# Where the first scores of the next head group, the transposed maxima and the values' products stand on TensorE in a sandwich layer of attention and experts

## The chip, the cores and the metric

The kernel runs as one program on all 8 cores of one Trainium2 chip. Each core computes the output of 256 tokens by itself; nothing is exchanged. A core has five engines with instruction queues of their own: TensorE (PE; its weight loads are PEld), VectorE (DVE), ScalarE (ACT), GpSimd (POOL) and SyncE (SP), the last for transfers here. They meet only at semaphores. The metric is the device time of the slowest core in microseconds; lower is better.

## The reference

Two batches of 1024 tokens of width 128. Each half of the layer is `x + layernorm(f(layernorm(x)))`. In the first, f is causal attention with 16 heads of 64 that share one set of keys, which are the values too, and a null key:

```python
kv = concatenate([null_kv, x @ Wkv]); q = (x @ Wq) * scale
sim = einsum('bhid,bjd->bhij', q, kv)
sim = where(causal_mask, mask_value, sim)
attn = softmax(sim)
out = einsum('bhij,bjd->bhid', attn, kv) ; return out @ Wout
```

In the second, f is a mixture of 8 experts (2 for each token, by a softmax gate) and one shared expert, each a swiglu.

## The kernel before

Attention runs over four **quads** of four heads. For each quad (q = 0 to 3) TensorE has these kinds of work, each of which the profile shows under a line of its own:

- `maximum_unit` (L795): 14 units in a quad, each a block of scores from which VectorE takes row maxima (`maxima`: L1194 with a mask, L1198 without). They are made one quad ahead. A unit goes to one of MB = 3 banks of `misc`, in turn, and so waits until the bank's use three earlier has been read (`take`).
- `turn_maxima` (L803): once VectorE has reduced all 14 units, their maxima are transposed. VectorE then multiplies them into rows of `q_hi` (`spread_rows`, L1219, two halves). Those rows subtract the maximum inside the scores' second product.
- `score(s)`: the scores of one **step** s, that is of some blocks of keys. Its high product (L838) needs the queries alone. Its low product (L842) also needs the spread rows. In the first step of a quad all high products come ahead of the low ones. ScalarE exponentiates a step's scores (L663, L670).
- `weigh(s)` (L894, the edge's part L901): the values' products with the exponentials of step s.
- `denominators(q - 1)` (L809): the sums of the quad before, which GpSimd has added up (L420, L514). VectorE inverts them (L1227 to L1243).
- `queries(q + 2)` (L780): split by ScalarE (L580) and VectorE (`low_queries`, L1183). A bank of `misc` holds them until then.

Quads 1 and 2, the middle ones, have five steps (positions 0 to 4), quads 0 and 3 six. Steps 0 to 5 are quad 0's, 6 to 10 quad 1's, 11 to 15 quad 2's, and 16 (`LQ`) is quad 3's first. Nothing is scheduled: the order on each engine is that of the code. Two tables set it on TensorE. `FILL` says which units, queries, transposed maxima and denominators stand at a position. `WEIGH_AT` says whose values' products do in quads 1 and 2. Each engine is a strict queue, so a wait of one TensorE instruction holds all behind it. On VectorE, the work of a quad stands in the order of `FILL`, with the denominators (in quad 0 the queries) last; once, at quad 1's start, two reductions (L1320, L1322) of `wout_sb` and `x_sb` stand ahead of the units.

GpSimd's sums (`add_up`) are made in place in `psums`, so they can't start before `weigh` of the quad's first step has read it:

```python
eng.wait_ge(probs_ready, s + 1)
eng.wait_ge(av_done, first_tile_of(s) + 1)
```

Of the kernel before, what the change touches and what calls it, by code (L numbers as in the profile page):

```python
# [61 lines left out]
def sandwich_layer(nc, x_own, x_keys, wq, wide_f, wide_b, wout, w_up, sw2, w2, select, out):  # L62
# [11 lines left out]
    QUADS = HEADS // QH  # L74
# [27 lines left out]
    steps, place, start = [], [], []  # L102
# [8 lines left out]
    S, NPB, QB = len(steps), 3, 3  # L111
    start.append(S)

    LQ = start[QUADS - 1]
    WEIGH_AT = [(0,), (), (1, 2), (), (3, 4)]
    BLOCK_STEPS = 2

    def total(parts):
# [33 lines left out]
    for g in range(KB):  # L152
        seen = P * (g + 1) + 2
        n = -(-seen // CH)
# [12 lines left out]

    WARM = (16, 3, 3, 8)
    WARM_LOADED, WARM_UNITS = (0, 4, 8), (4, 7, 8)
    FILL = {0: ["max"] * 4, 1: ["max"] * 4 + ["q"], 2: ["max"] * 5, 3: ["max", "den", "mt"], 4: []}  # L170

    def fill_of(q):
        if q == QUADS - 1:
# [37 lines left out]
    with ExitStack() as ctx:  # L211
# [545 lines left out]
        def _(pe):  # L757
# [52 lines left out]
                                   start=True, stop=True, skip_group_check=True)  # L810
                mm.then_inc(den_filled, 1)

            def score(s):
                q, parts = steps[s]
                par, pos = q % 2, place[s]
                if pos == 0:
# [29 lines left out]
                if pos == 0 or s in (BLOCK_STEPS, LQ + BLOCK_STEPS):  # L846

                    for part in made:
                        high(*part)
                    if q == 0:  # L850
                        pe.wait_ge(kv_low, 1 if pos == 0 else 2)
                    else:
                        pe.wait_ge(q_moved[q - 1], 16)
                    for part in made:

                        pe.wait_ge(rows_ready, 2 * q + (2 if part[2].stop > COLS // 2 else 1))
                        mm = low(*part)
                else:
                    if pos == 1:
                        pe.wait_ge(rows_ready, 2 * q + (2 if second else 1))  # L860
                    for part in made:
                        high(*part)
                        mm = low(*part)
# [163 lines left out]

            for s, (q, _) in enumerate(steps):
                pos, last = place[s], s == start[q + 1] - 1
                if last:  # L1030

                    make(q, pos, slice(None))
                if s + 1 < S and s + 1 >= BLOCK_STEPS:
                    score(s + 1)
                if not last:
                    make(q, pos, slice(0, 2))
                for n in WEIGH_AT[pos] if 0 < q < QUADS - 1 else (pos,):
                    if BLOCK_STEPS <= start[q] + n < S - 1:
                        weigh(start[q] + n)
                if not last:  # L1040
                    make(q, pos, slice(2, None))
                if s == LQ + BLOCK_STEPS:
                    denominators_of_block(0).then_inc(den_filled, 1)

# [467 lines left out]
```

## Time and profile before

| | |
|---|---|
| median of 3 runs | 125.98 us (125.81 to 125.98) |
| the profiled execution's own time | 125.95 us |
| its span, first to last instruction, slowest core | 124.2 us |
| the other cores' spans | 122.7 to 124.1 us |
| TensorE busy, of the span | 116.0 us, 93% |
| VectorE busy | 90.8 us, 73% |
| GpSimd busy | 80.0 us, 64% |
| ScalarE busy | 77.4 us, 62% |

Busy time counts an instruction from start to end, and matmuls overlap in the pipeline, so the distance from one start to the next says more than the busy share. The profiled execution's time is 1.75 us above its span; that part lies around the program.

### The profile page before, as it was taken

The numbers are of one execution on the slowest core, as the hardware profiler recorded it, in microseconds if no ns is written. First come the engines' busy times: TensorE is split into PE (matmuls) and PEld (weight loads), VectorE is DVE, ScalarE is ACT, GpSimd is POOL, SyncE is SP. The second block draws the span as 40 slices with busy tenths as digits, with TensorE's granted clock in tenths as the row PEclk, the third lists the DMA queues.
The fourth block names the chain that finished last, engine by engine and source line by source line (L and its number), as shares of the span: only waits on it lengthen the run. The fifth ranks groups of instructions, "written<-read, shape, count | busy, mean of one in ns | idle before, by whom it ended". The sixth has DMA issues, their size and how long they took to land.

```text
span 124.2 us, 2357 instructions; the slowest of 8 cores (122.7 to 124.2 us)
## 1 busy us (share of the span) xinstructions
PE 116.0 (93%) x795; PEld 83.2 (67%) x795; DVE 90.8 (73%) x251; ACT 77.4 (62%) x166; POOL 80.0 (64%) x82
## 2 busy tenths in 40 slices
PE   6998999999999999999999999999899999999960
PEld 2345667676846666276564566788499999988940
DVE  5586498887869668755757994685558498999923
ACT  4047895838498573059564633275857999965681
POOL 7012980698999999945899257087270899957700
PEclk9999999999999999999999999999999999999997
DMA  3899999147122250400000000000000000000001
GB/s 86 182 241 304 236 339 360 70 123 186 24 39 90 35 176 0 87 0 5 0 0 0 0 0 5 3 0 0 0 5 0 0 0 0 5 3 0 0 0 42
DMA packets 4463, 8.21 MB, mean 66 GB/s; under 512 B 412, under 2 KB 3676, under 8 KB 4324
## 3 DMA queue, kind: packets, MB, share of 16 engines
q1 hardware_dynamic: 4452, 8.07, 24.1%
q8 instruction: 6, 0.10, 0.4%
q14 instruction: 5, 0.04, 0.1%
HBM read 7.15 MB, written 0.13 MB: 59 GB/s over the span
## 4 chain that ended last, share of the span: by engine, by line
PE 70%; POOL 12%; issue 6%; DVE 5%; ACT 4%; POOLq 1%; DVEq 0%
PE o_ps L894 12%; POOL probs L546 12%; PE misc L795 10%; PE misc L951 8%; PE scores L842 8%; PE scores L838 7%; PE scores L1104 4%; PE misc L894 3%; PE misc L809 2%; PE misc L780 2%; PE scores L951 2%; DVE q_hi L1219 2%; PE misc L942 2%; PE scores L866 2%; PE misc L803 1%
## 5 line engine op out<-in xcount | busy, mean ns | idle before, releaser
L420 POOL TENSOR_TENSOR psums<-psums,probs 128x512 f32<-128x512 f32 (+6 forms) x27 | 30.0, 1110 | 9.2 <-issue 3.4
L670 ACT ACTIVATE probs<-scores 128x512 f32<-128x512 f32 (+3 forms) x20 | 15.3, 768 | 14.7 <-PE scores L866 7.3
L546 POOL TENSOR_TENSOR probs<-probs,comb_wide 128x256 f32<-128x256 f32 x22 | 18.5, 876 | 6.6 <-ACT comb_wide L741 4.5
L1194 DVE CUSTOM_DVE_ANT_0 misc<-misc,wideb_sb 128x258 f32<-128x258 f32 (+2 forms) x32 | 14.6, 471 | 8.0 <-PE misc L795 7.9
L481 POOL TENSOR_TENSOR wu_lo<-wu_raw,wu_hi 128x752 fp32r<-128x752 f32 x8 | 14.3, 1796 | 3.4 <-ACT wu_hi L585 3.4
L838 PE MATMUL scores<-q_split,keys_both 128*128 128x512 f32 (+3 forms) x48 | 15.9, 363 | 0.0
L1410 DVE TENSOR_TENSOR q_split<-probs,q_hi 128x256 fp32r<-128x256 f32 (+1 forms) x24 | 14.9, 644 | 1.2 <-ACT q_hi L729 1.2
L842 PE MATMUL scores<-q_hi,keys_both 128*128 128x512 f32 (+3 forms) x48 | 15.1, 353 | 0.7 <-DVE q_hi L1219 0.6
L1198 DVE TENSOR_REDUCE m_part<-misc 128x1 f32<-128x384 f32 (+2 forms) x24 | 12.9, 552 | 0.8 <-PE misc L795 0.7
L795 PE MATMUL misc<-keys_both,q_split 128*128 128x258 f32 (+5 forms) x42 | 11.6, 362 | 0.6 <-DVE m_part L1194 0.6
L894 PE MATMUL o_ps<-probs,v_sb 128*64 128x256 f32 (+6 forms) x108 | 12.0, 352 | 0.0
L729 ACT ACTIVATE q_hi<-probs 128x256 fp32r<-128x256 f32 (+1 forms) x24 | 9.6, 418 | 3.0 <-POOL probs L546 3.0
L842 PEld LDWEIGHTS scores<-q_hi,keys_both 128*128 128x128 f32 x48 | 8.9, 188 | 3.0 <-issue 1.6
L663 ACT ACTIVATE psums<-scores 128x512 f32<-128x512 f32 (+1 forms) x6 | 4.4, 742 | 10.3 <-PE scores L866 6.4
L951 PE MATMUL misc<-key_scale 128*128 128x512 bf16 x31 | 9.9, 491 | 1.0 <-POOL eps_sb L470 1.0
L1104 PE MATMUL scores<-xo_hi,wu_hi 128*128 128x256 f32 (+1 forms) x46 | 9.7, 291 | 0.8 <-DVE probs L1404 0.4
L1404 DVE TENSOR_TENSOR probs<-xk_sb,scores 128x256 f32<-128x256 f32 (+1 forms) x23 | 9.2, 411 | 1.4 <-ACT xk_sb L718 1.4
L838 PEld LDWEIGHTS scores<-q_split,keys_both 128*128 128x128 f32 x48 | 8.6, 188 | 2.0 <-issue 0.8
L894 PEld LDWEIGHTS o_ps<-probs,v_sb 128*64 128x64 f32 x108 | 6.5, 136 | 4.7 <-issue 2.9
L795 PEld LDWEIGHTS misc<-keys_both,q_split 128*128 128x128 f32 x42 | 6.6, 189 | 4.3 <-issue 2.4
L718 ACT ACTIVATE xk_sb<-scores 128x256 f32<-128x256 f32 (+1 forms) x23 | 8.6, 381 | 1.1 <-DVE probs L1404 0.8
L1104 PE MATMUL scores<-xo_hi,wu_lo 128*128 128x256 f32 (+1 forms) x46 | 9.1, 279 | 0.0
(195 smaller groups left out, 262.0 us busy)
## 6 DMA issues: line engine op xcount, KB each, us to landing
wu_raw<-w_up SPq DMA_DIRECT2D x8, 376.0 KB, 6.3
down_w<-w SPq DMA_DIRECT2D x1, 1408.0 KB, 13.2
q_hi<-q_split SPq DMA_DIRECT2D x3, 256.0 KB, 5.2
wout_sb<-wout SPq DMA_DIRECT2D x1, 512.0 KB, 8.9
heads_out<-select SPq DMA_DIRECT2D x1, 504.0 KB
psums<-wq SPq DMA_DIRECT2D x1, 384.0 KB, 6.6
xk_sb<-x_keys SPq DMA_DIRECT2D x2, 128.0 KB, 2.8
xk_sb<-x_keys SPq DMA_DIRECT2D x1, 256.0 KB, 4.9
```

Source lines behind the costliest of these rows:

```text
L420: eng.tensor_tensor(acc, acc, probs[:, step_no[s] % NPB, off:off + w], ALU.add).then_inc(summed, 1)
L481: pool.tensor_tensor(wu_lo[:, :, chunk(c)], wu_raw[:, c % NRAW, :, :], wu_hi[:, :, chunk(c)].bitcast(F32), ALU.subtract).then_inc(up_low, 1)
L546: pool.tensor_tensor(hidden[0:rows, i % NH, :], hidden[0:rows, i % NH, :], comb_wide[0:rows, gate, :], ALU.mult).then_inc(scaled, 1)
L670: done = act.activation(probs[:, step_no[s] % NPB, 0:total(parts) - first], step_cols(s)[:, first:total(parts)], ACT.Exp)
L795: mm = pe.matmul(bank[:, 0:n], queries_now[:, g * P:(g + 1) * P], k_hi[:, c0:c0 + n], start=True, stop=True)
L838: pe.matmul(dst, k_hi[:, kb * P:(kb + 1) * P], q_split[:, q % QB, cols], start=first, stop=False, skip_group_check=True)
L842: return pe.matmul(dst, k_lo[:, kb * P:(kb + 1) * P], q_hi[:, par, cols], start=False, stop=True, skip_group_check=True)
L894: mm = pe.matmul(bank[odd * DH:(odd + 1) * DH, dst], v_sb[:, kb, :], parity_of(src, odd), start=kb == 0 and (t0 == 0 or q == QUADS - 1), s ...
L951: pe.matmul(bank.rearrange("p (j n) -> p j n", j=CH // P), some, some.unsqueeze(1).broadcast_to([P, CH // P, P]), start=True, stop=True, s ...
L1104: mm = pe.matmul(up_bank(i)[0:rows, m, :], weights[:, m, c0:c0 + rows], tokens[:], start=m == 0 and weights is wu_hi and tokens is xo_hi, ...
L1194: dve.tensor_tensor_reduce(out=bank, in0=bank, in1=maskn[:, 3 * P + 2 - n:], scale=1.0, scalar=LOWEST, op0=ALU.add, op1=ALU.max, accum_out ...
L1410: dve.tensor_tensor(hidden_lo[0:rows, i % NHS, :], hidden[0:rows, i % NH, :], hidden_hi[0:rows, i % NHS, :].bitcast(F32), ALU.subtract).th ...
```

## The change

Two tables and the order of the last position of a quad change. Nothing is added or removed: each matmul, reduction and transfer stands in both programs.

```diff
-    WEIGH_AT = [(0,), (), (1, 2), (), (3, 4)]
+    WEIGH_AT = [(), (0, 1), (), (2, 3), (4,)]
...
-    FILL = {0: ["max"] * 4, 1: ["max"] * 4 + ["q"], 2: ["max"] * 5, 3: ["max", "den", "mt"], 4: []}
+    FILL = {0: ["max"] * 4, 1: ["max"] * 4 + ["q"], 2: ["max"] * 4, 3: ["max"] * 2, 4: ["mt", "den"]}
...
-            def score(s):
+            def score(s, meanwhile=None):
...
                     for part in made:
                         high(*part)
+                    if meanwhile:
+                        meanwhile()
...
             for s, (q, _) in enumerate(steps):
                 pos, last = place[s], s == start[q + 1] - 1
-                if last:
-
+                ahead = 2
+
+                def weigh_steps():
+                    for n in WEIGH_AT[pos] if 0 < q < QUADS - 1 else (pos,):
+                        if BLOCK_STEPS <= start[q] + n < S - 1:
+                            weigh(start[q] + n)
+
+                if last and q == 0:
                     make(q, pos, slice(None))
-                if s + 1 < S and s + 1 >= BLOCK_STEPS:
-                    score(s + 1)
-                if not last:
-                    make(q, pos, slice(0, 2))
-                for n in WEIGH_AT[pos] if 0 < q < QUADS - 1 else (pos,):
-                    if BLOCK_STEPS <= start[q] + n < S - 1:
-                        weigh(start[q] + n)
-                if not last:
-                    make(q, pos, slice(2, None))
+                    score(s + 1, weigh_steps)
+                elif last and q < QUADS - 1:
+                    score(s + 1, lambda: make(q, pos, slice(None)))
+                    weigh_steps()
+                elif not last:
+                    if s + 1 >= BLOCK_STEPS:
+                        score(s + 1)
+                    make(q, pos, slice(0, ahead))
+                    weigh_steps()
+                    make(q, pos, slice(ahead, None))
```

The first place is TensorE from quad 0 into quad 1, which begins at the low products (L842). Before:

```order
L803 MATMUL misc<-wide_sb,m_all 8x128 [waits unit_max,m_ready]
L838 MATMUL scores<-q_split,keys_both 128x512 [waits probs_ready,q_low]
L838 MATMUL scores<-q_split,keys_both 128x512
L842 MATMUL scores<-q_hi,keys_both 128x512 [waits rows_ready,q_moved1]
L842 MATMUL scores<-q_hi,keys_both 128x512 [waits rows_ready]
L866 MATMUL scores<-wideb_sb 128x128
L894 MATMUL o_ps<-probs,v_sb 64x192 [waits probs_ready]
```

And of the change:

```order
L803 MATMUL misc<-wide_sb,m_all 8x128 [waits unit_max,m_ready]
L838 MATMUL scores<-q_split,keys_both 128x512 [waits probs_ready,q_low]
L838 MATMUL scores<-q_split,keys_both 128x512
L896 MATMUL o_ps<-probs,v_sb 64x192 [waits probs_ready]
L896 MATMUL o_ps<-probs,v_sb 64x192
...
L842 MATMUL scores<-q_hi,keys_both 128x512 [waits rows_ready,q_moved1]
L842 MATMUL scores<-q_hi,keys_both 128x512 [waits rows_ready]
```

The values' products of quad 0's last step stand between the high and the low products now. (The file is two lines longer from here: L896 is L894 of before.)

The second place is TensorE at quad 1's positions 1 and 2, from the last two units of position 1 on. Before:

```order
L780 MATMUL misc<-early 128x256 x5
...
L795 MATMUL misc<-keys_both,q_split 128x386 [waits unit_max]
L795 MATMUL misc<-keys_both,q_split 128x512 [waits unit_max]
L894 MATMUL o_ps<-probs,v_sb 64x448 [waits probs_ready]
...
L795 MATMUL misc<-keys_both,q_split 128x386 [waits q_low]
```

And of the change:

```order
L896 MATMUL o_ps<-psums,v_sb 64x512 [waits o_copied,probs_ready]
...
L896 MATMUL o_ps<-probs,v_sb 64x448 [waits probs_ready]
...
L780 MATMUL misc<-early 128x256 x5
...
L795 MATMUL misc<-keys_both,q_split 128x386 [waits unit_max]
L795 MATMUL misc<-keys_both,q_split 128x512 [waits unit_max]
L795 MATMUL misc<-keys_both,q_split 128x386 [waits q_low]
L795 MATMUL misc<-keys_both,q_split 128x384 [waits unit_max]
```

The values' products of steps 0 and 1 stand at position 1, ahead of the queries, and none stand at position 2: its four units follow each other, the third in the bank that held the queries.

The third place is TensorE from quad 1 into quad 2. Before:

```order
L795 MATMUL misc<-keys_both,q_split 128x258 [waits unit_max]
L809 MATMUL misc<-psums,key_scale 64x512 [waits unit_max,sums_ready]
L809 MATMUL misc<-psums,key_scale 64x512
L803 MATMUL misc<-wide_sb,m_all 8x128 [waits unit_max,m_ready]
L838 MATMUL scores<-q_split,keys_both 128x512 [waits probs_ready,q_low]
...
L842 MATMUL scores<-q_hi,keys_both 128x512 [waits rows_ready,q_moved2]
```

And of the change:

```order
L896 MATMUL o_ps<-probs,v_sb 64x320 [waits probs_ready]
...
L838 MATMUL scores<-q_split,keys_both 128x512 [waits probs_ready,q_low]
L838 MATMUL scores<-q_split,keys_both 128x512
L803 MATMUL misc<-wide_sb,m_all 8x128 [waits unit_max,m_ready]
L809 MATMUL misc<-psums,key_scale 64x512 [waits unit_max,sums_ready]
L809 MATMUL misc<-psums,key_scale 64x512
L842 MATMUL scores<-q_hi,keys_both 128x512 [waits rows_ready,q_moved2]
```

The high products stand ahead of the transposed maxima, and the denominators between these and the low products. The values' products of steps 2 and 3 stand ahead of all that, and those of step 4 alone behind it. The order on VectorE, ScalarE, GpSimd and SyncE is the same in both programs.

## Rows read from the trace of the kernel before

**Rows 1.** The page: the chain that ended last, by engine.

```profile
PE 70%; POOL 12%; issue 6%; DVE 5%; ACT 4%; POOLq 1%; DVEq 0%
```

**Rows 2.** A stretch: length; TensorE, its loads, DVE, ACT, POOL busy; granted clock; DMA share.

```profile
84.00:90.00 6.00, 5.45 (x36) 3.77 (x36) 3.25 (x12) 4.29 (x15) 2.84 (x2) 1.00 0.00 0
```

**Rows 3.** What TensorE waited for, 30 to 75 us: total, times, longest.

```profile
PE scores L842 <- DVE q_hi L1219: 0.6, 3, 0.2
PE misc L795 <- DVE m_part L1194: 0.6, 2, 0.3
```

**Rows 4.** Timeline of TensorE, quads 0 to 3: start, duration, what, idle before.

```profile
34.83 0.39 PE L803 MATMUL misc<-wide_sb,m_all 128*8 128x128 f32 x2
35.14 0.74 PE L838 MATMUL scores<-q_split,keys_both 128*128 128x512 f32 x2
36.08 1.01 PE L842 MATMUL scores<-q_hi,keys_both 128*128 128x512 f32 x2 [0.20 <-DVE q_hi L1219]
...
37.09 0.66 PE L894 MATMUL o_ps<-probs,v_sb 128*64 128x192 f32 x8
...
37.90 0.50 PE L838 MATMUL scores<-q_split,keys_both 128*128 128x512 f32 x1
...
39.10 0.47 PE L795 MATMUL misc<-keys_both,q_split 128*128 128x130 f32 x2
39.50 1.08 PE L894 MATMUL o_ps<-psums,v_sb 128*64 128x512 f32 x4
...
42.89 0.44 PE L795 MATMUL misc<-keys_both,q_split 128*128 128x384 f32 x1 [0.29 <-DVE m_part L1194]
...
44.12 0.40 PE L838 MATMUL scores<-q_split,keys_both 128*128 128x512 f32 x1
...
45.26 0.66 PE L795 MATMUL misc<-keys_both,q_split 128*128 128x386 f32 x2
45.85 1.95 PE L894 MATMUL o_ps<-probs,v_sb 128*64 128x448 f32 x16
47.73 0.80 PE L795 MATMUL misc<-keys_both,q_split 128*128 128x386 f32 x3
```

**Rows 5.** The same from quad 1 into quad 2, and quad 2's denominators.

```profile
49.47 1.08 PE L809 MATMUL misc<-psums,key_scale 128*64 128x512 f32 x4
50.48 0.39 PE L803 MATMUL misc<-wide_sb,m_all 128*8 128x128 f32 x2
50.79 0.73 PE L838 MATMUL scores<-q_split,keys_both 128*128 128x512 f32 x2
51.73 1.01 PE L842 MATMUL scores<-q_hi,keys_both 128*128 128x512 f32 x2 [0.21 <-DVE q_hi L1219]
...
70.41 1.08 PE L809 MATMUL misc<-psums,key_scale 128*64 128x512 f32 x4
```

**Rows 6.** Timeline of VectorE, same columns, quads 0 and 1.

```profile
35.25 1.29 DVE L1219 TENSOR_TENSOR q_hi<-misc,wide_sb 8x512 fp32r<-8x512 f32 x2 [1.13 <-PE misc L803]
...
38.02 1.22 DVE L1320 TENSOR_REDUCE w_sum<-wout_sb 128x8 f32<-128x1024 f32 x1
...
39.73 0.30 DVE L1194 CUSTOM_DVE_ANT_0 misc<-misc,wideb_sb 128x130 f32<-128x130 f32 x1
...
44.95 1.41 DVE L1183 TENSOR_TENSOR q_split<-misc,q_split 64x512 fp32r<-64x512 f32 x2 [0.89 <-ACT q_split L580]
46.39 0.57 DVE L1194 CUSTOM_DVE_ANT_0 misc<-misc,wideb_sb 128x386 f32<-128x386 f32 x1
...
54.01 0.69 DVE L1243 TENSOR_TENSOR heads_out<-o_sb,inv 128x512 f32<-128x512 f32 x1
```

**Rows 7.** Timeline of GpSimd, same columns, quad 2's sums.

```profile
57.24 2.66 POOL L420 TENSOR_TENSOR psums<-psums,probs 128x896 f32<-128x896 f32 x2 [3.16 <-ACT probs L670]
...
67.05 0.26 POOL L514 TENSOR_TENSOR psums<-psums,probs_edge 8x32 f32<-8x32 f32 x1
```

**Rows 8.** The chain in order of time: what one product of 512 columns moves it by.

```profile
48.53 0.23 PE scores L838
```

## The prediction, made before the changed kernel ran

> **What bounds the kernel now.** I read the chain that ended last first: 70% of it is TensorE, 12% GpSimd and 5% VectorE [rows 1]. Then TensorE's waits between 30 and 75 us, the stretch that the change touches. There are only two kinds: three waits for the spread rows and two for a unit's maxima, together 1.2 us [rows 3]. Then TensorE's timeline, for where they lie. So through quads 0 to 3 TensorE sets the pace, the matmuls are the same in both programs, and what the change is worth is the difference between the holds that it removes and those that it makes. VectorE's timeline tells how late each thing is that TensorE would wait for, and GpSimd's how late the sums are.
>
> **How long a hold is.** The idle time that the profile lists understates a hold, since the modelled end of a matmul covers its pipeline. A product of 512 columns lasts 0.39 us [rows 4] but moves the chain by 0.23 [rows 8], so 0.16 has to be added. The wait at 36.08 us, listed as 0.20, is then 0.36. The second low product behind it waits again, for the second half of the rows: the two last 1.01 where the two high ones, which wait for nothing, last 0.74 [rows 4], another 0.27. Into quad 2 it is the same: 51.73 us, 0.21 listed, 1.01 for the pair [rows 5]. Into quad 3 only the first half is needed; the third of the three waits is as long as the others [rows 3], 0.36. Sum over the three entries: 0.63 + 0.63 + 0.36 = 1.6 us. The other hold is the unit at 42.89, the fourth in a row on three banks: 0.29 is listed, about 0.40 with the tail of a shorter matmul, and it comes twice [rows 3], so 0.8 us. All holds before: 2.4 us.
>
> **What the change takes away.** Call the start of the transposed maxima M. The first low product starts at M + 1.25 (34.83 to 36.08, 50.48 to 51.73) and the second, by VectorE's two halves of 0.65 each (1.29 for both, from M + 0.42) [rows 6] and the same 0.14 after them, at M + 1.77. Into quad 1 TensorE now has 0.31 for the transpose, 0.6 for the high products and 0.8 for the values' products of step 5 (37.09 to 37.90 [rows 4]) in between, 1.7 in all and more with the changes of kind: both waits vanish, 0.63 gained. Into quads 2 and 3 it has the transpose and the denominators, 0.31 + 1.01 (49.47 to 50.48 [rows 5]) = 1.32. That covers the first wait, and leaves 0.2 of the second's into quad 2. Denominators can't have been the cover before: they stood ahead of the transpose. There they hid VectorE's last units; now values' products of two steps (1.88, 45.85 to 47.73 [rows 4]) and the high products do, longer than the denominators. So the transpose isn't held. Of the 0.8 for the fourth unit in a row at position 1 all is gained, since the values' products of steps 0 and 1 now stand after two units. Everything the change removes: 2.4 - 0.2 = 2.2 us.
>
> **What it adds.** The values' products also covered VectorE at two places where they no longer stand. I price each by VectorE's rows.
>
> 1. Quad 1, position 0. After M VectorE spreads the rows, splits queries, and reduces `wout_sb` and `x_sb` before it can take a unit: the first unit starts at 39.73 and is read at 40.03 [rows 6], which is M + 5.2, and none of it depends on the order of TensorE. Before, TensorE reached unit 0 at 39.10 [rows 4] and then had 1.0 us of values' products (39.50 to the next start, 0.07 less than it lasts) after unit 1, so that unit 3, which takes unit 0's bank, found it free. Now unit 0 comes 0.63 and a change of kind earlier, at about 38.4, and units 1, 2 and 3 follow at once (three larger units last 0.80 at 47.73, 0.64 without the tail [rows 4]): unit 3 would start at 38.9 and is held until 40.1. **1.2 us.**
> 2. Quad 1, position 2. The third unit takes the bank of the queries, which VectorE releases at 44.95 + 1.41 = 46.36 [rows 6], 2.24 after the scores at 44.12 [rows 4] that follow the queries. Before, values' products of 1.88 stood there. Now it is reached after the scores (1.14) and two units (0.5), 1.65 after: held 0.65. The fourth needs the first unit's maxima, which VectorE begins only at 46.39, 0.57 long [rows 6]: ready 0.6 after the queries' release where TensorE needs 0.2, held 0.45. **1.1 us.**
> 3. Quad 2, position 0. VectorE inverts denominators until 54.01 + 0.69 = 54.70 [rows 6], M + 4.2. TensorE reaches unit 0 at M + 1.77 + 0.5 (the second low product and the mask) + 0.8 (values' products of one step, as at 37.09) + 1.2 (scores, 37.90 to 39.10 [rows 4]) = M + 4.3, so VectorE is just free; unit 0 is read 0.7 later, and unit 3 is reached after 0.5. **0.2 us.**
> 4. Quad 2, position 2, no queries: the fourth unit waits for the first alone. That one lasts 0.42 on TensorE and 0.57 and the read-out on VectorE, some 1.1 after its start, where three units need 0.65. **0.45 us.**
>
> Holds made: 1.2 + 1.1 + 0.2 + 0.45 = 3.0, against 2.2 removed: **+0.8 us**. Behind quad 3's start both programs are the same and the chain runs through TensorE to 84 us, then through the norms, the gate and GpSimd, each begun by the one before. So 0.8 arrives whole: 125.95 + 0.8 = 126.75, I say 126.8. The profiled execution stands 0.03 below the median, which I don't correct.
>
> **What rests on cover.** GpSimd's sums of a quad now start behind the values' products of step 0, which end some 1.9 us after the scores of position 1 instead of ahead of them, about 2.9 us later than before in quad 2 (57.24 [rows 7] becomes 60.1). The seven sums follow each other and the last piece ends at 67.31 [rows 7], then 70.2. Quad 2's denominators, the first to want them, come at 70.41 before [rows 5] and at about 71.2 now. It costs nothing, with 1.0 to spare; without that cover each further 0.1 us of GpSimd would be one of the kernel. Exponentials keep their distance: a buffer of `probs` is wanted by ScalarE at least two steps after the products that free it. The queries' transfers are issued and landed some steps ahead as before. The misc bank of the denominators is wanted by unit 2 of the next quad, 3 us after VectorE's first transposition.
>
> **Rivals.**
> - *Faster: VectorE is not behind.* Both terms under 1 and 2 rest on VectorE's row being fixed to M. If it reached the units earlier (a reduction begun sooner, units taken at less than their 0.5 to 0.6 each), only the removed 2.2 would count: 123.8 at most; with term 1 alone left, 125.0. For it: the three entries surely gain, and the holds of before are small on the profile. Against: no row on VectorE between 35.25 and 39.73 waits for TensorE's later work. It decides from the point where the four terms make less than 2.2. Chance 0.1.
> - *No change.* The terms make 2.2 to 2.45, for which term 1 or 2 must be a half of what I say; TensorE might lose less around a change of kind, since the products now stand in fewer, longer groups. 125.7 to 126.2. Chance 0.13.
> - *GpSimd becomes the bound.* If the sums run 1.5 us longer than I think, the denominators of quad 2 hold TensorE by 0.4 and more: 127.2 to 127.8. For it: the seven sums follow each other with hardly a gap from 57.24 to 67.31 [rows 7], so nothing of a later start is caught up. Against: 1.0 us of slack. Chance 0.1.
> - *TensorE's clock.* With a hold of 1.2 us the engine may be granted 1.2 instead of 2.4 GHz. The trace had a granted clock of 1.00, the higher level, between 84 and 90 us, where TensorE was busy 5.45 of 6 us [rows 2]. At the lower level the 0.23 of a product is 0.46, and a position of 3 us would cost 3 more: 129.5. Chance 0.03. The Trainium skill ("TensorE: Matmul & The Clock Gate", Part 1: The HAM clock gate) states that the throttled state is the default and activity releases it. By that rule more idle time speaks against the change, beyond the sum; the trace with 1.00 through 0.55 us of idle time agrees that so little doesn't do it, and shows no hold like term 1's.
>
> **Numbers.** Forecast 126.8, chance 0.64, itself from 126.4 to 127.2. The range from 126.0 to 127.4 leaves out the faster rival, half of no change and half of the slow ones, 0.2 together. About 0.2% (0.25 us) can't be told from no change: faster 0.1, same 0.13, slower 0.77.
>
> **What would show it.** The waits for L1219 gone into quads 1 and 3, and 0.1 to 0.2 left into quad 2, on a second low product. A wait of more than 1 us before a unit of 256 columns shortly ahead of 40.1 us, with VectorE's first unit at 39.7 still. A wait for the split queries (L1183's successor) at about 47.5. Two to four waits for `m_part`, over 2 us in total, in the place of two. Quad 2's denominators at 71.2 instead of 70.4. I am wrong if the unit at position 0 doesn't wait, if VectorE's rows slide forward with TensorE's, or if the denominators of quad 2 wait for GpSimd.

## The result, and the profile after

The change made the kernel slower, by about twice as much as forecast:

| | median | lowest to highest | runs |
|---|---|---|---|
| before | 125.93 us | 125.81 to 125.98 | 4 |
| after | 127.61 us | 127.47 to 128.09 | 4 |

The ratio is 1.0141, with a 95% interval from 1.0118 to 1.0164: +1.7 us where +0.8 was forecast, and outside the stated range. The profiled execution took 127.67 us with a span of 125.9 (before 125.95 and 124.2). Now and then an execution, of any of these kernels, runs nearly 10% longer with cores at a lower granted clock, and those are left out of every time given here.

In after's trace the lines of the file stand up to nine further down: L1203 is L1194 of before, L1252 is L1243, L944 is L942.

In the page of after, the chain that ended last has changed hands (compare [rows 1]):

```profile
PE 59%; DVE 15%; POOL 12%; issue 7%; ACT 5%; POOLq 1%; DVEq 0%
```

VectorE had 5% of it and has 15%. What TensorE waits for between 30 and 80 us (total, times, longest) tells where:

```profile
PE misc L795 <- DVE m_part L1203: 2.1, 4, 1.1
PE misc L944 <- DVE heads_out L1252: 0.8, 1, 0.8
PE misc L795 <- DVE q_split L1192: 0.5, 1, 0.5
```

Of [rows 3] nothing is left: no wait for spread rows, and the four waits for maxima are others. The second row was in nobody's sum: L944, the first output projection, waits for normalised heads. TensorE's timeline of after shows the places (start, duration, what, idle before):

```profile
36.66 0.74 PE L842 MATMUL scores<-q_hi,keys_both 128*128 128x512 f32 x2
...
40.19 0.38 PE L795 MATMUL misc<-keys_both,q_split 128*128 128x256 f32 x1 [1.09 <-DVE m_part L1203]
...
47.18 0.44 PE L795 MATMUL misc<-keys_both,q_split 128*128 128x386 f32 x1 [0.52 <-DVE q_split L1192]
47.88 0.44 PE L795 MATMUL misc<-keys_both,q_split 128*128 128x384 f32 x1 [0.27 <-DVE m_part L1203]
...
51.98 0.39 PE L803 MATMUL misc<-wide_sb,m_all 128*8 128x128 f32 x2
...
53.31 0.95 PE L842 MATMUL scores<-q_hi,keys_both 128*128 128x512 f32 x2
...
57.31 0.39 PE L795 MATMUL misc<-keys_both,q_split 128*128 128x256 f32 x1 [0.42 <-DVE m_part L1203]
...
63.59 0.44 PE L795 MATMUL misc<-keys_both,q_split 128*128 128x384 f32 x1 [0.31 <-DVE m_part L1203]
...
67.69 0.39 PE L803 MATMUL misc<-wide_sb,m_all 128*8 128x128 f32 x2
...
71.30 1.08 PE L809 MATMUL misc<-psums,key_scale 128*64 128x512 f32 x4
...
78.54 1.58 PE L944 MATMUL misc<-wout_sb,heads_out 128*128 128x128 f32 x12 [0.79 <-DVE heads_out L1252]
```

The pair of low products into quad 1 lasts 0.74 like a pair that waits for nothing, where it lasted 1.01 [rows 4]; into quad 2 it lasts 0.95, so the 0.2 that was to be left is there, inside the group. The five listed holds of the walk sum to 2.61, and by the tail that the walk added (up to 0.16 for each) to at most 3.4, against 3.0. Quad 2's denominators start at 71.30, where they started at 70.41 [rows 5]: **+0.89**, forecast about 71.2. Up to here the sum of the walk holds.

The clock did not fall, though a hold as long as term 1's was one of the rivals' conditions: between 39 and 41 us TensorE was busy for 0.91 of 2 us and the granted clock was 1.00, as it was from 30 to 90 us.

Behind this point TensorE's matmuls are the same in both programs. Yet the projection stood at 76.78 before and stands at 78.54 now, +1.76. The other 0.87 comes between the two, and the wait in front of it lists 0.79. VectorE's timelines show who is late. Before, in the same columns:

```profile
66.45 1.29 DVE L1219 TENSOR_TENSOR q_hi<-misc,wide_sb 8x512 fp32r<-8x512 f32 x2 [0.57 <-PE misc L803]
...
69.56 0.69 DVE L1243 TENSOR_TENSOR heads_out<-o_sb,inv 128x512 f32<-128x512 f32 x1
...
71.31 0.42 DVE L1256 SCALAR_TENSOR_TENSOR x_rest<-x_sum,x_sb 128x256 f32<-128x256 f32 x1
71.76 0.23 DVE L1362 TENSOR_SCALAR take_mean<-wide_sb 128x128 f32<-128x128 f32 x1
72.02 0.72 DVE L1227 STREAM_TRANSPOSE den_t<-misc 128x512 f32<-128x512 f32 x1
...
73.81 0.79 DVE L1243 TENSOR_TENSOR heads_out<-o_sb,inv 128x512 f32<-128x512 f32 x1
```

And after:

```profile
68.11 1.29 DVE L1228 TENSOR_TENSOR q_hi<-misc,wide_sb 8x512 fp32r<-8x512 f32 x2 [1.81 <-PE misc L803]
...
71.22 1.37 DVE L1252 TENSOR_TENSOR heads_out<-o_sb,inv 128x512 f32<-128x512 f32 x1
...
73.65 1.23 DVE L1265 SCALAR_TENSOR_TENSOR x_rest<-x_sum,x_sb 128x256 f32<-128x256 f32 x1
74.91 0.37 DVE L1371 TENSOR_SCALAR take_mean<-wide_sb 128x128 f32<-128x128 f32 x1
75.31 0.72 DVE L1236 STREAM_TRANSPOSE den_t<-misc 128x512 f32<-128x512 f32 x1
...
77.10 1.30 DVE L1252 TENSOR_TENSOR heads_out<-o_sb,inv 128x512 f32<-128x512 f32 x1
```

VectorE enters quad 3 at 68.11 instead of 66.45, 1.66 later. It goes by the transposed maxima, and these moved by as much (66.03 before, 67.69 now), further than TensorE as a whole. Counted over the quad, the values' products of one more step (half of 65.15 to 67.02, 0.94) and the high products (0.67) now stand ahead of them, and the denominators (1.0) went behind, 0.6 together. Then it falls back further: the first `heads_out` takes 0.68 longer, `x_rest` 0.81, `take_mean` 0.14, the second `heads_out` 0.51, 2.14 in all. The second `heads_out` ended at 74.60 and ends at 78.40, 3.80 later. It had had 2.18 to spare (76.78 less 74.60). So the hold is 3.80 - 2.18 - 0.89 = 0.73, and 0.79 is listed. With the 0.14 from the end of `heads_out` to the start of the projection it is the 0.87.

GpSimd's timeline of after shows what stands beside the stretched operations:

```profile
70.03 0.26 POOL L514 TENSOR_TENSOR psums<-psums,probs_edge 8x32 f32<-8x32 f32 x1
70.26 1.79 POOL L481 TENSOR_TENSOR wu_lo<-wu_raw,wu_hi 128x752 fp32r<-128x752 f32 x1
73.40 1.80 POOL L420 TENSOR_TENSOR psums<-psums,probs 128x384 f32<-128x384 f32 x2 [1.35 <-issue]
...
76.06 1.79 POOL L481 TENSOR_TENSOR wu_lo<-wu_raw,wu_hi 128x752 fp32r<-128x752 f32 x1
```

The split L481 ends at 72.05 and `heads_out` at 72.59; the other ends at 77.85 and `heads_out` at 78.40: each time 0.54 or 0.55 behind, somewhat less than the 0.69 of a `heads_out` that meets nobody. The time in the row of VectorE is waiting, and it shows in the duration, not as idle time. Before, the same split ran from 67.27 to 69.07, while VectorE transposed, and was over at 69.56. It was GpSimd that slid onto VectorE: the split comes 2.99 later than before, since the sums ahead of it start behind the values' products, and `heads_out` only 1.66 later. The section on the cores says that the engines meet only at semaphores; these two don't: the duration of VectorE's instruction depends on what GpSimd runs beside it. The Trainium skill ("SBUF — State Buffer", section "Who interferes with whom") states that a VectorE instruction with two SBUF inputs contends with a GpSimd instruction that reads SBUF, and that the order of issue decides which one blocks. These rows agree; one run below does not.

GpSimd's sums themselves end at 70.29 where 70.2 was forecast, and the denominators don't wait.

### The profile page after: what moved, and what is told of

Read it like the earlier page. It is cut to its first block, busy times and chain, and to the rows that moved or that the text cites. A ratio compares the mean times of both kernels' runs of the same rounds, so it can differ in the third digit from the quotient of the medians.

```text
span 125.9 us, 2357 instructions; the slowest of 8 cores (124.5 to 125.9 us)
## 1 busy us (share of the span) xinstructions
PE 115.7 (92%) x795; PEld 83.1 (66%) x795; DVE 92.9 (74%) x251; ACT 76.7 (61%) x166; POOL 79.9 (63%) x82
## 4 chain that ended last, share of the span: by engine, by line
PE 59%; DVE 15%; POOL 12%; issue 7%; ACT 5%; POOLq 1%; DVEq 0%
POOL probs L546 11%; PE o_ps L896 10%; PE misc L795 9%; PE misc L953 8%; PE scores L838 6%; PE scores L842 5%; PE scores L1113 4%; DVE q_split L1192 2%; DVE heads_out L1252 2%; PE scores L953 2%; PE misc L896 2%; PE misc L780 2%; PE misc L944 2%; DVE misc L1203 1%; PE misc L803 1%
## 5 line engine op out<-in xcount | busy, mean ns | idle before, releaser
L1203 DVE CUSTOM_DVE_ANT_0 misc<-misc,wideb_sb 128x258 f32<-128x258 f32 (+2 forms) x32 | 14.5, 472 | 6.6 <-PE misc L795 6.5
L481 POOL TENSOR_TENSOR wu_lo<-wu_raw,wu_hi 128x752 fp32r<-128x752 f32 x8 | 14.3, 1788 | 3.4 <-ACT wu_hi L585 3.4
L842 PE MATMUL scores<-q_hi,keys_both 128*128 128x512 f32 (+3 forms) x48 | 14.9, 353 | 0.0
L896 PE MATMUL o_ps<-probs,v_sb 128*64 128x256 f32 (+6 forms) x108 | 12.4, 351 | 0.0
L953 PE MATMUL misc<-key_scale 128*128 128x512 bf16 x31 | 10.0, 493 | 1.0 <-POOL eps_sb L470 1.0
L896 PEld LDWEIGHTS o_ps<-probs,v_sb 128*64 128x64 f32 x108 | 6.7, 136 | 5.8 <-issue 4.2
L842 PEld LDWEIGHTS scores<-q_hi,keys_both 128*128 128x128 f32 x48 | 8.8, 188 | 2.6 <-issue 1.6
L1228 DVE TENSOR_TENSOR q_hi<-misc,wide_sb 8x512 fp32r<-8x512 f32 x8 | 5.3, 685 | 5.2 <-PE misc L803 5.2
```

Of the source, the lines that this page charges most:

```text
L481: pool.tensor_tensor(wu_lo[:, :, chunk(c)], wu_raw[:, c % NRAW, :, :], wu_hi[:, :, chunk(c)].bitcast(F32), ALU.subtract).then_inc(up_low, 1)
L842: return pe.matmul(dst, k_lo[:, kb * P:(kb + 1) * P], q_hi[:, par, cols], start=False, stop=True, skip_group_check=True)
L896: mm = pe.matmul(bank[odd * DH:(odd + 1) * DH, dst], v_sb[:, kb, :], parity_of(src, odd), start=kb == 0 and (t0 == 0 or q == QUADS - 1), s ...
L953: pe.matmul(bank.rearrange("p (j n) -> p j n", j=CH // P), some, some.unsqueeze(1).broadcast_to([P, CH // P, P]), start=True, stop=True, s ...
L1203: dve.tensor_tensor_reduce(out=bank, in0=bank, in1=maskn[:, 3 * P + 2 - n:], scale=1.0, scalar=LOWEST, op0=ALU.add, op1=ALU.max, accum_out ...
```

## The experiments

Each was compared with runs of the kernel before on its own chip; their medians were 125.93 to 125.98. Diffs are against after unless said.

### Is it VectorE's lateness in quad 3?

**Small work of VectorE out of the way.** `x_rest` and `take_mean` stand behind the second `heads_out`.

```diff
-            link(without_mean(x_rest[:], x_sb[:], x_sum[:], TB))
-            link(dve.tensor_scalar(take_mean[:], ident, -1.0 / D, None, ALU.add))
             normalize_quad(QUADS - 2)
+            link(without_mean(x_rest[:], x_sb[:], x_sum[:], TB))
+            link(dve.tensor_scalar(take_mean[:], ident, -1.0 / D, None, ALU.add))
```

> The changed kernel with two small VectorE operations (the residual without its mean, 1.23 us in its trace, and the matrix that takes the mean, 0.37) moved behind the inversion of quad 2's denominators. Theory (the part that I missed): TensorE reaches the projection at 77.7 us and is held until VectorE's normalised heads of quad 2, done at 78.4; without these two operations ahead they are done near 76.9, the hold of 0.8 goes, 126.8. Rival (the missing 0.8 is lost in TensorE's own rows or in a slower core, and the heads are only the last of several late things): 127.6, no change.

127.00 us, ratio 1.0079 (1.0061 to 1.0097): 0.6 of the 1.7 is gone. The projection no longer waits (TensorE's timeline):

```profile
77.69 1.60 PE L944 MATMUL misc<-wout_sb,heads_out 128*128 128x128 f32 x12
```

That is 0.91 behind before's 76.78, as the denominators are: with this one cover restored the walk's +0.89 arrives at the projection. So the half of the loss that the forecast missed is this hold. The time is +1.0 by the ratio, from 0.8 to 1.2, which the walk's 0.9 lies within. The profile places a small rest behind the projection: `x_rest`, now beside GpSimd's split of chunk 7, takes 2.00, and VectorE's last sum ends at 82.35, where before's 81.24 and the 0.91 would give 82.15.

**GpSimd's split out of VectorE's way.** The split of chunk 6 stands behind the sums of quad 3's first steps, next to that of chunk 7.

```diff
-            for c in range(LOW_FIRST + len(LOW_ON_POOL), NCHUNK - 1):
+            for c in range(LOW_FIRST + len(LOW_ON_POOL), NCHUNK):
                 low_experts(c)
-            low_experts(NCHUNK - 1)
```

(The loop now stands where the single call stood.)

> The changed kernel with GpSimd's split of weight chunk 6 moved behind its sums of quad 3's first two steps; VectorE's order is untouched. Theory (a VectorE operation with two inputs in SBUF waits until GpSimd's running instruction ends): the normalised heads at 71.2 last 0.69 instead of 1.37, the residual 0.42 instead of 1.23 because it comes ahead of the sums, the heads of quad 2 are done by 76.7, TensorE isn't held: 126.8. Rival (these operations are long for another reason, such as their operands' place): their durations stay, 127.6.

127.80 us, ratio 1.0144 (1.0126 to 1.0162): no gain. VectorE's timeline says why:

```profile
71.18 0.69 DVE L1250 TENSOR_TENSOR heads_out<-o_sb,inv 128x512 f32<-128x512 f32 x1
...
72.92 0.42 DVE L1263 SCALAR_TENSOR_TENSOR x_rest<-x_sum,x_sb 128x256 f32<-128x256 f32 x1
73.37 1.07 DVE L1369 TENSOR_SCALAR take_mean<-wide_sb 128x128 f32<-128x128 f32 x1
...
76.27 1.84 DVE L1250 TENSOR_TENSOR heads_out<-o_sb,inv 128x512 f32<-128x512 f32 x1
```

With GpSimd idle the first two are back at 0.69 and 0.42, to the hundredth those of before: their stretch was GpSimd's. But `take_mean` now meets the sums (1.07 for 0.23), and the second `heads_out` the two splits, 75.76 to 79.75. It ends at 78.11 and the projection still waits 0.56. The wait was moved, not removed. The 0.23 that the projection gained was lost behind it: VectorE's five sums, beside the second split and that of `down_w`, take 5.10 (3.38 in after), and TensorE waits another 0.2 for `den_t`.

**Shorter instructions on GpSimd.** If VectorE waits for one instruction, four of a quarter each should cut the wait.

```diff
-                pool.tensor_tensor(wu_lo[:, :, chunk(c)], wu_raw[:, c % NRAW, :, :],
-                                   wu_hi[:, :, chunk(c)].bitcast(F32), ALU.subtract).then_inc(up_low, 1)
+                for part in range(4):
+                    a, b = c * CW + part * CW // 4, c * CW + (part + 1) * CW // 4
+                    done = pool.tensor_tensor(wu_lo[:, :, a:b], wu_raw[:, c % NRAW, :, a - c * CW:b - c * CW],
+                                              wu_hi[:, :, a:b].bitcast(F32), ALU.subtract)
+                done.then_inc(up_low, 1)
```

> The changed kernel with GpSimd's split of each weight chunk (one instruction of 1.79 us) issued as four of a quarter of the columns. Theory (VectorE's operation with two SBUF inputs waits for the end of the GpSimd instruction that runs, not of its work): the normalised heads at 71.2 last at most 0.69 + 0.45 in place of 1.37, those at 77.1 likewise, the hold at the projection shrinks to 0.2 or less, 126.9 to 127.1. Rival (the two share bandwidth evenly for as long as both have work): durations as before the split, 127.6.

128.27 us, ratio 1.0184 (1.0165 to 1.0203): slower still. VectorE's and then GpSimd's timeline:

```profile
55.42 2.32 DVE L1255 TENSOR_TENSOR heads_out<-o_sb,inv 128x512 f32<-128x512 f32 x1
...
71.97 1.79 DVE L1255 TENSOR_TENSOR heads_out<-o_sb,inv 128x512 f32<-128x512 f32 x1
...
78.25 0.69 DVE L1255 TENSOR_TENSOR heads_out<-o_sb,inv 128x512 f32<-128x512 f32 x1
```

```profile
70.98 2.22 POOL L483 TENSOR_TENSOR wu_lo<-wu_raw,wu_hi 128x188 fp32r<-128x188 f32 x4
...
77.21 3.17 POOL L483 TENSOR_TENSOR wu_lo<-wu_raw,wu_hi 128x188 fp32r<-128x188 f32 x4
```

The four follow each other every 0.55, so `heads_out`, ready at 71.97, had ends at about 72.1 and 72.6 to get in at, and got in only behind the last, at 73.20 (it ends at 73.76). The expectation was wrong. Six us later it went the other way: VectorE ran in 0.69 and GpSimd's four took 0.95 longer. In the run above VectorE got in between two splits. So the order of issue doesn't tell here, other than in the Trainium skill's sentence above: by it `heads_out` would have got in at 72.1. What decides which one yields between instructions that follow without a gap I can't say; short ones didn't help.

The loss itself lies earlier. The edit splits every chunk, and at quad 2's start `heads_out`, ready at 55.42, waited for the last of four GpSimd instructions that ended at 57.19: 2.32, where it took 1.48 in after. The unit that waits behind it, term 3's, is held 1.26 instead of 0.42, while the projection's wait is shorter (0.60).

**Both splits held back** until the second `heads_out` is done: no split of a chunk beside either.

```diff
+            pool.wait_ge(o_done, QUADS - 1)
+            for c in range(LOW_FIRST + len(LOW_ON_POOL), NCHUNK):
                 low_experts(c)
```

(As in the second experiment, and with the wait.)

> The changed kernel with GpSimd's chunks 6 and 7 behind its sums and waiting for the normalised heads of quad 2, so that no chunk runs while VectorE makes either heads; VectorE's order is untouched. Theory (the lag at the projection is nothing but VectorE's two-input operations waiting while GpSimd runs, seen to last through four chunks in a row when these were split): both heads last 0.7 to 0.8, the projection isn't held, 127.0 as with VectorE's two operations moved. Rival (the chunks come too late for what follows them, or the heads stay long): 127.6 or more.

135.42 us, ratio 1.0752 (1.0733 to 1.077), a bad miss. Its first half came out: both `heads_out` take 0.69 and the projection doesn't wait, though VectorE enters quad 3 as late as in after. So the lateness alone doesn't make the hold; it takes the stretch too. But the splits run into VectorE's own share of quad 3's sums (VectorE's, then GpSimd's timeline):

```profile
76.51 0.69 DVE L1251 TENSOR_TENSOR heads_out<-o_sb,inv 128x512 f32<-128x512 f32 x1
77.40 10.45 DVE L420 TENSOR_TENSOR psums<-psums,probs 128x512 f32<-128x512 f32 x5 [0.19 <-ACT probs L669]
```

```profile
77.28 3.99 POOL L481 TENSOR_TENSOR wu_lo<-wu_raw,wu_hi 128x752 fp32r<-128x752 f32 x2 [1.24 <-DVE heads_out L1251]
82.38 2.44 POOL L531 TENSOR_TENSOR early<-down_w,early 128x1024 fp32r<-128x1024 f32 x1 [1.10 <-PE scores L873]
```

Five sums take 10.45; in after three take 2.23 and two 1.15. TensorE then waits 5.26 for `den_t`, and the granted clock falls to 0.50, between 86 and 95 us. The loss is the two together.

### The terms of the walk

**Term 1 by itself.** The reductions L1329 and L1331 stand behind the sixth unit of quad 1, not ahead of the first.

```diff
-                if q == 1:
-                    dve.wait_ge(wout_loaded, 16)
-                    link(dve.tensor_reduce(w_sum[:], wout_sb[:], AX_X, ALU.add))
...
+                        if q == 1 and i == 5:
+                            dve.wait_ge(wout_loaded, 16)
+                            link(dve.tensor_reduce(w_sum[:], wout_sb[:], AX_X, ALU.add))
...
```

> The changed kernel with the two reductions of wout_sb and x_sb (1.22 and 0.42 us) taken from the head of quad 1 on VectorE and put behind its sixth unit, into VectorE's idle 1.46 us there. Theory (unit 3 of quad 1 is held 1.2 us because VectorE's first unit comes so late): that hold falls to about 0, all behind it moves up by 1.2, 126.4. Rival (the hold reappears at the next units, since VectorE has the same work to do): 127.3 to 127.6.

126.75 us, ratio 1.0061 (1.0043 to 1.0079): 0.86 gained. TensorE's timeline:

```profile
39.00 0.39 PE L795 MATMUL misc<-keys_both,q_split 128*128 128x256 f32 x1 [0.15 <-DVE m_part L1203]
...
77.36 1.58 PE L944 MATMUL misc<-wout_sb,heads_out 128*128 128x128 f32 x12 [0.80 <-DVE heads_out L1252]
```

The hold of 1.09 is 0.15, and 0.86 of the 0.94 arrives. It arrives because VectorE slides forward with TensorE; the projection still waits 0.80. My expectation, 126.4, had all of the 1.2 arrive.

**Both edits**, this and the first.

> The changed kernel with both edits on VectorE: the two reductions behind quad 1's sixth unit, and the residual and the mean's matrix behind quad 2's heads. Theory (two separate holds, at unit 3 and at the projection): the two gains add, 127.6 - 0.9 - 0.6 = 126.1. Rival (they cover the same lag of VectorE): 126.7.

131.19 us, ratio 1.0413 (1.0393 to 1.0434). The projection's hold is gone, and a larger one came (VectorE's, then GpSimd's timeline):

```profile
79.05 4.83 DVE L420 TENSOR_TENSOR psums<-psums,probs 128x512 f32<-128x512 f32 x4 [0.50 <-DVE psums L420]
```

```profile
81.25 2.35 POOL L532 TENSOR_TENSOR early<-down_w,early 128x1024 fp32r<-128x1024 f32 x1 [3.96 <-PE scores L874]
```

In after VectorE's last sum ended at 82.98 and GpSimd's split of `down_w` began at 83.03. Here GpSimd comes at 81.25, its start given by TensorE's scores, while VectorE is still at its sums; the last ends 0.28 behind that split. TensorE waits 2.42 for `den_t`. With the first edit alone the five sums ended at 82.35 and the split began at 82.21, so the last sum was just in ahead of it. Two good edits together crossed an edge that neither showed alone. The granted clock fell too (the stretch's busy times, and the clock ahead of the DMA share):

```profile
78.00:90.00 12.00, 9.58 (x76) 7.92 (x75) 8.65 (x15) 4.04 (x11) 4.84 (x2) 0.81 0.00 1
```

In after the same stretch has 1.00 with TensorE busy for 11.24 of 12 us. The rows tell the two apart. TensorE stood idle from 81.9 to 84.4 us. From 86 to 92 us it was busy without a gap, and the granted clock was 0.50. The 16 matmuls of the projection into `scores` take 3.62, and 1.95 in after. From L925 to the first L953 TensorE needs 7.13 us (84.38 to 91.51) and in after 4.32 (83.58 to 87.90): 2.8 are the clock's, beside the 2.4 of the hold. Less the 1.8 by which the projection comes earlier (76.74 against 78.54) that makes 3.4 of the 3.6 by which this kernel is slower than after. Core 4 of the same execution has the same hold of 2.4, its clock stayed at 1.00 from 84 to 90 us, and its span is 126.5 us, where the slowest core's is 129.5. So such a hold alone doesn't settle that the clock falls, and what does is open.

### The parts of the change

**The order without the new `WEIGH_AT`**, and **the new `WEIGH_AT` in the old order** (against before). "The order" is here the new order at a quad's end together with the new `FILL`; no run takes these two apart.

```diff
-    WEIGH_AT = [(), (0, 1), (), (2, 3), (4,)]
+    WEIGH_AT = [(0,), (), (1, 2), (), (3, 4)]
```

> The changed kernel with WEIGH_AT of before: high products ahead of the transpose and denominators behind it, but the values' products back at positions 0, 2 and 4. Theory (the loss is the cover that moved, the order at a quad's end is a gain): the holds at unit 3 of position 0, at the queries' bank and at position 2 are gone, the one at position 1's fourth unit is back (0.4 twice), the transpose may be held some 0.3 because fewer products stand ahead of it: about 125.2, faster than before. Rival (the order at the end is worth nothing because VectorE's next late thing takes its place): 125.9 or more.

```diff
-    WEIGH_AT = [(0,), (), (1, 2), (), (3, 4)]
+    WEIGH_AT = [(), (0, 1), (), (2, 3), (4,)]
```

> The kernel before with the new WEIGH_AT alone; its FILL and its order at a quad's end stay. Theory (the cover that moved costs, and the order at the end earns only what offsets part of it): the waits for the spread rows stay (1.6 us), unit 3 of quad 1 is held about 0.5, position 2 with its five units in a row 1.5 and 0.9, and the projection waits for VectorE's heads again: some 3 us over the kernel before, 129. Rival (the order at the end is without effect in either company): as the change, 127.6.

The order alone: 126.06 us, 1.001 (1.0 to 1.0019), no change where I had expected a gain. The waits, 30 to 78 us:

```profile
PE misc L803 <- DVE m_all L1214: 1.4, 2, 0.7
PE misc L795 <- DVE m_part L1203: 0.6, 2, 0.3
...
```

The three waits for spread rows have become two for the maxima ahead of the transposition: no products of the quad's last steps stand ahead of it here, and the cover is gone. The table alone: 129.32 us, 1.0267 (1.0223 to 1.0312), the four runs in two groups at 128.8 and 129.8. It leaves the three waits for spread rows and brings those of terms 2 and 4 (0.49, 0.26, 0.31), term 1's at 0.39 in place of 1.09, a new one of 0.16 for position 2's fifth unit, none for term 3, and the one at the projection (0.60). On the slowest core something else comes in (TensorE's timeline, core 3, where L894 takes 1.95 for the same 16 matmuls in after):

```profile
50.28 2.90 PE L894 MATMUL o_ps<-probs,v_sb 128*64 128x384 f32 x16
```

Between 49 and 52 us its granted clock was 0.50. On core 1 it stayed at 1.00, and from quad 0's transposed maxima to those of quad 1 that core needs 17.73 us (34.55 to 52.28) and core 3 19.43 (33.67 to 53.10). So 1.7 us of this core's time are the clock's, though both cores list the same waits. In each of the four executions the slowest core has the same mean clock, 0.987. At a clock of 1.00 throughout the projection stands 44.24 behind quad 0's transposed maxima (core 1), 43.67 in after and 41.95 in before. There the table costs 2.3 in the old order and the new order takes 0.6 of it off; the rest of the 1.7 between 129.32 and 127.61 goes with the clock, which fell on the slowest core with the old order and not with the new one. Either way the table is the loss.

**Cover kept, the last steps apart** and **one step at each position**:

```diff
-    WEIGH_AT = [(), (0, 1), (), (2, 3), (4,)]
+    WEIGH_AT = [(0,), (), (1, 2), (3,), (4,)]
```

> The changed kernel with WEIGH_AT = [(0,), (), (1, 2), (3,), (4,)]: cover at positions 0 and 2 as before, one step's products ahead of the high products so that the transpose isn't held as in the run with the order alone, one behind the low ones. Theory: the holds left are the one of position 1 (0.4 twice), 0.2 to 0.4 for the copied heads at quad 1's position 0, 0.2 for the second low product; one more change of kind in each middle quad costs 0.5 together: about 125.3. Rival (what is won is given back at the projection, since VectorE starts later): 126 to 126.4.

```diff
-    WEIGH_AT = [(), (0, 1), (), (2, 3), (4,)]
+    WEIGH_AT = [(0,), (1,), (2,), (3,), (4,)]
```

> The changed kernel with one step's products at each position, WEIGH_AT = [(0,), (1,), (2,), (3,), (4,)]. Theory: position 1's fourth unit is covered too (0.8 less than the run beside it), and two more changes of kind in each middle quad than before cost 1.0 together: 125.1 to 125.5. Rival (VectorE is the bound over the whole quad, so cover anywhere only moves its lag): equal to the run beside it or slower, 125.6 to 126.4.

The first: 125.86 us, 0.9994 (0.9978 to 1.001). It gives back its gain, as the rival had it, at the projection (0.54) and at the fourth unit of position 1. The second: **125.29 us**, 0.995 (0.9935 to 0.9965). TensorE's waits, 30 to 78 us:

```profile
PE misc L944 <- DVE heads_out L1252: 0.5, 1, 0.5
PE o_ps L896 <- ACT o_sb L602: 0.2, 1, 0.2
```

Every hold of the walk is gone, those of before and those of the change. With the values' products of step 0 back at position 0, GpSimd's split ends at 68.53, ahead of the first `heads_out` (69.47), which takes 0.69; the second still meets the next split (1.84). The same table in the old order (against before):

> The kernel before with WEIGH_AT = [(0,), (1,), (2,), (3,), (4,)] alone, its FILL and its order at a quad's end as they were. Theory (the new order is worth the waits for the spread rows once one step's products stand ahead of the transpose): those waits stay, 1.6 us more than in the run with one step at each position, its 0.7 at the projection less, 126.2. Rival (the even spread alone makes the gain): 125.3.

126.39 us, 1.0038 (1.0025 to 1.005). It has the three waits for spread rows (0.6 listed) and the same 0.5 at the projection. Between these two the order is worth 1.1 us. My terms for it, 1.6 less 0.2, are not all that differs: with the old `FILL` a fifth unit at position 2 waits 0.16, and with the new order the values' products wait 0.24 for the copied heads (`o_sb`).

**One step at each position, with VectorE's small work moved** (the diffs of this pair and of the first experiment together):

> The changed kernel with one step's products at each position, and the residual and the mean's matrix behind quad 2's heads on VectorE. Theory: what was left in the run with one step at each position was a hold of 0.7 at the projection (0.55 listed); it goes, 125.3 - 0.7 = 124.6. Rival (GpSimd's chunk 7 holds VectorE's heads anyway): 125.0 to 125.3.

**124.70 us** (124.53 to 124.79), ratio 0.9901 (0.9885 to 0.9917): faster than both kernels. Of TensorE's waits between 30 and 80 us the one of 0.2 for `o_sb` is left, and no other.

VectorE's timeline shows the second `heads_out` ahead of GpSimd's split, with `x_rest` and `take_mean` carrying the stretch where nobody waits for them:

```profile
72.55 0.75 DVE L1252 TENSOR_TENSOR heads_out<-o_sb,inv 128x512 f32<-128x512 f32 x1
73.22 0.96 DVE L1265 SCALAR_TENSOR_TENSOR x_rest<-x_sum,x_sb 128x256 f32<-128x256 f32 x1
74.21 1.69 DVE L1373 TENSOR_SCALAR take_mean<-wide_sb 128x128 f32<-128x128 f32 x1
```

## Where the prediction failed, and what of it held

**The sign and its mechanism held.** The change moved cover away from VectorE's late places and lost more than it gained at the entries. What the walk claimed up to quad 2's denominators, +0.8, measured +0.89. That the two are so close is in part luck. By the transposed maxima (50.48 and 66.03 before, 51.98 and 67.69 after), less the 0.6 of work that now stands ahead of quad 2's and later ones and the 0.04 by which after's quad 0 starts later, quad 1 lost 0.9 where the terms gave 1.3, and quad 2 lost 0.2 where they gave a gain of 0.2.

**What it takes away.** The holds at the entries went as forecast, and the order's worth of 1.1 us between two kernels with equal tables is near their price, 1.4, though it is not made of them alone. One sum of the prediction is off: by its own numbers (0.42 + 1.29 + 0.14) the second low product starts at M + 1.85, not 1.77, which doesn't change the 0.2 left into quad 2 by more than 0.1. And 126.8 with 3 us for the clock would be 129.8, not 129.5.

**Term 1**, 1.2: listed as 1.09, and 0.86 of time came back when its cause was moved. VectorE's first unit stood still, at 39.77, as the step said. **Term 2**, 1.1: 0.52 and 0.27 listed, 0.8 and up to 1.1 with the tails. **Term 3**, 0.2: 0.42 listed, so it was mis-sized, by at least 0.2. VectorE's `heads_out` ahead of that unit, 0.69 in the row I used, took 1.48 (from 55.51) beside GpSimd's split, which ended at 56.44. The cause of the larger miss already stood here in small. **Term 4**, 0.45: 0.31 listed, 0.47 with the tail.

**What rests on cover.** GpSimd's sums end at 70.29, forecast 70.2, and no denominators wait for them. But "It costs nothing" missed what follows them: the split of a weight chunk comes 2.99 later with them, and that put it beside `heads_out`.

**The step that failed** is this one: "Behind quad 3's start both programs are the same and the chain runs through TensorE to 84 us [...] So 0.8 arrives whole." The programs are the same, but the distance between the engines isn't. I had followed how late VectorE is to each place that the change touches, and GpSimd's sums to the end of theirs, but not how late VectorE is when quad 3 begins. The values' products and high products ahead of the transposed maxima moved these by 1.66 where TensorE moved by 0.89, and that alone left 2.18 - 1.66 + 0.89 = 1.4 us to spare. The rest went when GpSimd's later instructions came to stand beside VectorE's: 2.14 us of stretch, a term that the sum doesn't have, and a hold of 0.79. The slack was there to be read, 76.78 less 74.60; the stretch was not, since before only the second `heads_out` shows any of it (0.79 for 0.69). Of the 1.7 lost, 0.9 is the walk's and 0.87 this hold. Of the rivals only the one on GpSimd forecast 127.2 to 127.8, and for another reason, a wait for its sums that didn't come.

Nor were the expectations behind it good. Four of the twelve missed on the same point, the second, third and fourth experiments and the pair of edits, since I priced what an edit frees and not what the freed instruction then runs into. The order alone and the kept cover missed the gain that was expected (126.06 for 125.2, 125.86 for 125.3), and term 1 by itself gave 0.86 of 1.2.

## What to carry to other kernels

When an edit moves work that covers another engine, follow that engine's lateness to the next place where somebody waits for it, past the edit and to the end of the phase: the part of the program that is "the same in both" still starts with other distances between the engines, and has its slack in two rows of the profile. Try the cover spread, one piece for each position, before bundling it: here the two bundled tables each opened holds that the spread one didn't have. And where VectorE and GpSimd both read SBUF, take the duration of a VectorE operation as a place in time, not as its size, and look at what the moved one will stand beside.

## What the runs showed of the hardware

- A `heads_out` of VectorE, with two SBUF inputs, ends 0.54 to 0.56 us behind the GpSimd instruction that it met: 0.69 becomes up to 1.84, 2.32 beside four short ones, and the waiting is inside its duration. Five sums beside GpSimd's splits of the chunks and of `down_w` took 10.45 us.
- Against four GpSimd instructions of 0.58 that follow each other, VectorE once let two of their ends go by (ready at 71.97, in at 73.20), once three (ready at 55.42, in at 57.19), and once got in at once at GpSimd's expense (0.69, from 78.25).
- `take_mean`, with one SBUF input, met it too: 0.23 alone, 0.37, 1.07 and 1.69 beside GpSimd. The Trainium skill ("SBUF — State Buffer", section "Who interferes with whom") counts `tensor_scalar` among the operations that can take both ports; the rows agree.
- With both edits on VectorE, TensorE stood idle from 81.9 to 84.4 us; its granted clock was 1.00 up to 85 us and 0.50 from 86 to 92, where the engine was busy without a gap and 16 matmuls took 3.62 us instead of 1.95. On another core of the same execution, behind the same hold, it stayed at 1.00. With the table alone it fell on two of eight cores that list the same waits as a third. Single holds of 1.09 and 1.26 left it at 1.00.
